# Attention's output: mixed values loaded without their empty rows, biases as one row added during attention

### Which function is being tuned?

```python
# x: (32, 64, 256) f32; ctx: (32, 1601, 256) f32; 16 heads of 16
def xattn(x_q, x_k, x_v, W_Q, b_Q, W_K, b_K, W_V, b_V, W_O, b_O):
    Q, K, V = (x_q @ W_Q + b_Q), (x_k @ W_K + b_K), (x_v @ W_V + b_V)   # each split into heads
    attn = softmax(Q K^T / sqrt(16))
    return (attn @ V, heads joined) @ W_O + b_O

x = x + xattn(layernorm(x), ctx, ctx, ...)
x = x + ssm(layernorm(x), ...)            # selective scan over the 64 latents
x = x + experts(layernorm(x), ...)        # 8 experts, 2 for each token
```

### What was edited?

The scratch's columns are reordered, so that head groups 0 and 2 stand in its first half and 1 and 3 in its second. `attention_output` loads only the 16 rows of values of each head, with eight DMAs a chunk where one was, so that the 256 features fill two tiles of 128 rows; the multiply, the mixed tile and the product with `W_O` go by two tiles where they went by four. Both biases become one row: `W_O`, `b_V` and `b_O` are loaded in the first block, `b_V W_O` is projected behind the queries and added to `b_O`, and GpSimd adds that row to `x_tok` in sixteen operations during attention's batches 2 to 5. The matrix that selects the rows of the inverse is made by VectorE from the identity, in four copies. Some semaphores are shared between stages.

```diff
 load_constants, sync engine
+            sp.dma_start(s.wo[:, :, :], d.W_O.rearrange("(a p) n -> p a n", p=P)).then_inc(s.o_loaded, 16)
+            sp.dma_start(s.bv[:, :], column_tiles(d.b_V), allow_slow_non_contiguous=True).then_inc(s.o_loaded, 16)
+            sp.dma_start(s.bo[:, :], d.b_O.rearrange("(a n) -> a n", a=1).to_broadcast([P, DIM])).then_inc(s.o_loaded, 16)
             for c in range(2):
                 load_context(sp, d, s, 0, c)
 normalize_and_project_queries
+            dve.wait_ge(s.o_loaded, 48)                                  # dve_end
+            nc.vector.tensor_copy(bv_wide[:, :, :], s.bv[:, :].rearrange("p (g a) -> p g a", a=1)
+                                  .to_broadcast([P, KD, P])).then_inc(bv_widened, 1)
+            dve.wait_ge(bias_projected, 1)
+            nc.vector.tensor_tensor(s.bo[:, :], s.bo[:, :], banks[0][:, 0:DIM], ALU.add)
+        def project_bias(pe):                                            # after the last chunk of queries
+            pe.wait_ge(s.o_loaded, 48)
+            pe.wait_ge(bv_widened, 1)
+            pe.wait_ge(copied, KD * LN_GROUPS - 3)
+            for g in range(KD):
+                last = nc.tensor.matmul(banks[0][:, 0:DIM], bv_wide[:, g, :], s.wo[:, g, :],
+                                        start=(g == 0), stop=(g == KD - 1))
 attention, GpSimd
+                if 2 <= b < 2 + LN_GROUPS:
+                    add_bias((b - 2) * GT, (b - 1) * GT)     # x_tok[:, t, :] += bo, tile by tile
 attention_output
-                sp.dma_start(mixed[:, batches, :, :].rearrange("p b g l -> p b (g l)"),
-                             d.mixed.rearrange("b p n -> p b n")[:, batches, :]).then_inc(mixed_loaded[c], 16)
+                for half in range(2):
+                    for j in range(HPG):
+                        first = half * SIDE + j * HD
+                        sp.dma_start(mixed[first:first + HD, batches, :],
+                                     d.mixed.rearrange("b p n -> p b n")[32 * j:32 * j + HD, batches,
+                                                                         half * P:(half + 1) * P]) \
+                            .then_inc(s.group_loaded[c], 16)
-        def add_values_bias(act, c): ...
-        def act_start(act): ...
-            nc.gpsimd.memset(row_of[:, :, :], 0.0).then_inc(row_of_made, 1)
-            nc.gpsimd.affine_select(out=row_of[:, :, :], ...)
-            nc.gpsimd.tensor_tensor(s.x_tok[:, :, :], s.x_tok[:, :, :], ...)
                 for i in range(PAIR):
-                    last = nc.tensor.matmul(spread[t % SPREAD_RING][:, i, :],
-                                            row_of[:, 4 * b:4 * b + 4, :].rearrange("p j i -> p (j i)"), inverse[:, :],
-                                            start=True, stop=True)
+                    for half in range(2):
+                        last = nc.tensor.matmul(spread[t % SPREAD_RING][half * SIDE:(half + 1) * SIDE, i, :],
+                                                row_of[:, 4 * b:4 * b + 4, :].rearrange("p j i -> p (j i)"),
+                                                inverse[:, half * P:(half + 1) * P],
+                                                start=True, stop=True, skip_group_check=True)
         def project(pe, c):
-            pe.wait_ge(biased, G * (c + 1))
             for t in range(CT * c, CT * (c + 1)):
+                pe.wait_ge(divided, t + 1)
...
-                for g in range(G):
+                for g in range(KD):
+        def make_rows(c):
+            rows = slice(c * 4 * CB, (c + 1) * 4 * CB)
+            nc.vector.tensor_copy(row_of[:, rows, :], s.ident[:, rows].rearrange("p (q a) -> p q a", a=1)
+                                  .to_broadcast([P, 4 * CB, HD])).then_inc(row_of_made, 1)
         def dve_before(dve, c):
             if c == 0:
+                make_rows(0)
+                make_rows(1)
                 dve.wait_ge(sums_loaded, 16)
                 nc.vector.reciprocal(inverse[:, :], inverse[:, :]).then_inc(inverted, 1)
+                make_rows(2)
+                make_rows(3)
                 divide(dve, 0)
...
-            dve.wait_ge(bias_added, 1)
```

More of the change, by code:

```diff
@@ L42, in place, with mixed_column @@
     return (g % 2) * 4 + (g // 2) * 2 + pair % 2
+def mixed_column(g):
+    return ((g % 2) * 2 + g // 2) * LATENTS
 def column(h):
@@ L64 @@
 VW = HD + 1
+TOKENS_LOADED, MIXED_LOADED, RESULTS_LOADED = 16, 16 * 9, 16 * 10
 class Names:
@@ L218, in load_x @@
                 sp.dma_start(s.x_tok[:, tiles, :], d.x.rearrange("(t p) d -> p t d", p=P)[:, tiles, :]) \
-                    .then_inc(s.x_loaded[g], 16)
+                    .then_inc(s.group_loaded[g], 16)
             load_x(0)
@@ L252, in normalize_and_project_queries @@
         tile_mask = ctx.enter_context(nc.sbuf_tensor("tile_mask", [P, HPM], F32))
+        bv_wide = ctx.enter_context(nc.sbuf_tensor("bv_wide", [P, KD, P], F32))
+        bv_widened = ctx.enter_context(nc.semaphore("bv_widened"))
+        bias_projected = ctx.enter_context(nc.semaphore("bias_projected"))
         banks = [ctx.enter_context(nc.psum_tensor(f"q_bank{i}", [P, BANK], F32)) for i in range(4)]
@@ L277, in dve_before @@
         def dve_before(dve, g):
-            dve.wait_ge(s.x_loaded[g], 16)
+            dve.wait_ge(s.group_loaded[g], TOKENS_LOADED)
         def dve_end(dve):
@@ L289, in dve_end @@
                 nc.vector.memset(v[:, :, :, HD:VW], 1.0)
+            dve.wait_ge(s.o_loaded, 48)
[10 more added lines that the diff above has]
+                                        start=(g == 0), stop=(g == KD - 1))
+            last.then_inc(bias_projected, 1)
         def pe_after(pe, c):
@@ L302, in pe_after @@
                 last.then_inc(projected, 1)
+            if c == LN_GROUPS - 1:
+                project_bias(pe)
         def act_after(act, c):
@@ L474, in _, with add_bias @@
                 split(0, c)
+            def add_bias(first, last):
+                for t in range(first, last):
+                    nc.gpsimd.tensor_tensor(s.x_tok[:, t, :], s.x_tok[:, t, :], s.bo[:, :], ALU.add)
             prepare(0, 0)
@@ L670, in mix @@
                         last = nc.tensor.matmul(
-                            acc[32 * j:32 * j + VW, par * DIM + g * LATENTS:par * DIM + (g + 1) * LATENTS],
+                            acc[32 * j:32 * j + VW,
+                                par * DIM + mixed_column(g):par * DIM + mixed_column(g) + LATENTS],
                             s.values[par][0:rows, t, h, :], p[0:rows, column(h):column(h) + LATENTS],
@@ L722, in sem @@
             return ctx.enter_context(nc.semaphore(name))
-        G = HEADS // 4
         SPREAD_RING, OUTS_RING = 2, 3
@@ L728, in attention_output @@
         CT = BANK // P
[L729 to L736, removed]
-        outs = [ctx.enter_context(nc.psum_tensor(f"o_outs{i}", [P, BANK], F32)) for i in range(OUTS_RING)]
[L738 to L744, removed]
+        NCH = TOK // BANK
+        mixed = sb("mixed_b", [P, BATCH, KD * LATENTS])
+        mixed_T = sb("mixed_T", [P, KD, TOK])
+        row_of = sb("row_of", [P, P, HD])
+        inverse = sb("inverse", [P, DIM])
+        spread = [ctx.enter_context(nc.psum_tensor(f"o_spread{i}", [P, PAIR, KD * LATENTS], F32)) for i in range(SPREAD_RING)]
+        outs = [ctx.enter_context(nc.psum_tensor(f"o_outs{i}", [P, BANK], F32)) for i in range(OUTS_RING)]
+        sums_loaded, row_of_made = sem("o_sums_loaded"), sem("row_of_made")
+        inverted, spread_done, divided = sem("o_inverted"), sem("o_spread_done"), sem("o_divided")
+        projected, added = sem("o_projected"), sem("o_added")
         def sp_start(sp):
@@ L750, in sp_start @@
                 batches = slice(c * CB, (c + 1) * CB)
-                sp.dma_start(mixed[:, batches, :, :].rearrange("p b g l -> p b (g l)"),
-                             d.mixed.rearrange("b p n -> p b n")[:, batches, :]).then_inc(mixed_loaded[c], 16)
-            load_ssm_weights(sp, d, s)
-        def add_values_bias(act, c):
-            act.wait_ge(divided, CT * (c + 1))
-            for g in range(G):
-                part = mixed_T[:, g, c * BANK:(c + 1) * BANK]
-                nc.scalar.activation(part, part, ACT.Identity, bias=bv[:, g:g + 1]).then_inc(biased, 1)
@@ L779, in pool_start @@
+            load_ssm_weights(sp, d, s)
         def pool_start(pool):
             clear_ssm_weights(nc, pool, s)
-            nc.gpsimd.memset(wo[:, :, :], 0.0).then_inc(cleared, 1)
-            nc.gpsimd.memset(bv[:, :], 0.0).then_inc(cleared, 1)
-            nc.gpsimd.memset(row_of[:, :, :], 0.0).then_inc(row_of_made, 1)
[L784 to L791, removed]
         def spread_inverses(pe, c):
+            pe.wait_ge(row_of_made, c + 1)
             for t in range(CT * c, CT * (c + 1)):
@@ L799, in spread_inverses @@
                     b = PAIR * t + i
-                    last = nc.tensor.matmul(spread[t % SPREAD_RING][:, i, :],
```

(45 more changed lines are left out.)

### Where does the old version spend its time?

The page is one execution under the profiler, slowest core; times in us unless marked ns, Lnnn a source line. Parts: engine busy times, 40 slices in busy tenths (PEclk is TensorE's granted clock), DMA queues, the critical chain, the costliest instruction groups (busy, mean ns, idle before and its releaser), DMA issues. The chain is left out here.

```text
span 2454.1 us, 65059 instructions
## 1 busy us (share of the span) xinstructions
PE 2254.3 (92%) x28672; PEld 1852.3 (75%) x28672; DVE 1537.6 (63%) x2661; ACT 1161.9 (47%) x1605; POOL 875.4 (36%) x637
## 2 busy tenths in 40 slices
PE   5999999999999999999999978967999999399994
PEld 3899999999999999998999966433444447299994
DVE  4555556565655556555555524277998985688885
ACT  2455555555555555555555533634444441165651
POOL 2221222222122222222222120127988982155551
PEclk8999999999999999999999988876565658599997
DMA  2111111111111111111111020014321220556664
GB/s 87 42 46 38 47 44 45 40 42 50 38 45 46 39 46 38 53 38 45 40 45 46 18 79 25 5 54 119 91 65 52 62 55 1 189 197 223 217 224 130
DMA packets 128381, 172.24 MB, mean 70 GB/s; under 512 B 17457, under 2 KB 108593, under 8 KB 127938
## 3 DMA queue, kind: packets, MB, share of 16 engines
q1 hardware_dynamic: 118290, 151.41, 20.6%
q0 software_dynamic: 4416, 12.06, 1.5%
q10 hardware_dynamic: 5392, 4.59, 0.6%
HBM read 128.05 MB, written 23.20 MB: 62 GB/s over the span
## 5 line engine op out<-in xcount | busy, mean ns | idle before, releaser
L503 DVE TENSOR_REDUCE max_part<-work 128x1 f32<-128x384 f32 (+1 forms) x1024 | 539.1, 570 | 239.3 <-PE work L631 215.9
L566 ACT ACTIVATE probs<-scores 128x1024 f32<-128x1024 f32 (+1 forms) x416 | 423.7, 1027 | 397.5 <-PE scores L656 381.9
L463 POOL TENSOR_TENSOR ctx_lo<-ctx_whole,ctx_hi 128x768 fp32r<-128x768 f32 (+1 forms) x128 | 232.1, 1814 | 1035.1 <-DVE ctx_hi L486 1027.3
L498 DVE SCALAR_TENSOR_TENSOR keys_lo<-work,bk,keys_hi 128x384 fp32r<-128x384 f32 (+1 forms) x256 | 162.6, 635 | 263.6 <-ACT keys_hi L545 263.6
L1161 POOL TENSOR_TENSOR xn_T<-delta_rep,xn 128x1024 f32<-128x1024 f32 x128 | 299.2, 2359 | 73.0 <-ACT xn L1178 37.0
L621 PE MATMUL work<-wv_hi,ctx_hi 128*128 128x256 f32 (+1 forms) x832 | 243.0, 292 | 2.0
L650 PE MATMUL scores<-q_hi,keys_hi 64*128 64x256 f32 (+1 forms) x1664 | 241.9, 283 | 0.0
L650 PE MATMUL scores<-q_lo,keys_hi 64*128 64x256 f32 (+1 forms) x1664 | 237.3, 277 | 0.0
L650 PE MATMUL scores<-q_hi,keys_lo 64*128 64x256 f32 (+1 forms) x1664 | 237.3, 277 | 0.0
L670 PE MATMUL acc<-probs,values 128*17 128x64 f32 x13312 | 230.5, 220 | 4.0 <-ACT probs L566 4.0
L621 PE MATMUL work<-wv_hi,ctx_lo 128*128 128x256 f32 (+1 forms) x832 | 233.7, 281 | 0.0
(11 more groups left out here) (230 smaller groups left out, 4809.7 us busy)
## 6 DMA issues: line engine op xcount, KB each, us to landing
xs<-in_w_T SPq DMA_DIRECT2D x46, 1024.0 KB, 7.1
ctx_whole<-in_ctx_T SPq DMA_DIRECT2D x96, 384.0 KB, 3.2
delta_rep<-delta SPq DMA_DIRECT2D x256, 64.0 KB, 2.0
ctx_whole<-in_ctx_T SPq DMA_DIRECT2D x32, 449.0 KB, 3.4
scratch_mixed<-mixed ACTq DMA_DIRECT2D x32, 128.0 KB, 1.7
mixed_b<-scratch_mixed SPq DMA_DIRECT2D x4, 1024.0 KB, 13.4
scratch_z<-z SPq DMA_DIRECT2D x16, 256.0 KB, 2.3
zg<-scratch_z SPq DMA_DIRECT2D x16, 256.0 KB, 3.1
```

What stands on the lines that cost most here:

```text
L463: nc.gpsimd.tensor_tensor(ctx_lo[c][:, :, 0:n], s.ctx_whole[c % 2][:, :, 0:n], ctx_hi[c][:, :, 0:n].bitcast(F32), ALU.subtract).then_inc(l ...
L498: nc.vector.scalar_tensor_tensor(keys_lo[par][:, m, start:start + n], bank[:, 0:n], s.bk[:, m:m + 1], keys_hi[par][:, m, start:start + n]. ...
L503: nc.vector.reduce_max(max_part[par][:, place(pair), c:c + 1], bank[:, 0:CHUNKS[c][1]], AX) \
L566: nc.scalar.activation(probs[slot][0:rows, :], scores[slot][0:rows, :], ACT.Exp, scale=1.0 / HD ** 0.5).then_inc(exp_done, 1)
```

### How long did it take before?

| what | before |
|---|---|
| time, median of 3 | 2461.84 us (2460.69 to 2464.84) |
| profiled execution: its own time, its span | 2455.81 us, 2454.1 us |
| mean granted clock of TensorE | 0.896 |
| TensorE matmuls busy | 2254.3 us (92%) |
| VectorE busy | 1537.6 us (63%) |
| ScalarE busy | 1161.9 us (47%) |
| GpSimd busy | 875.4 us (36%) |
| attention output's block, first to last instruction | about 1455.5 to 1527.4 us of the span |

### What happened to the run time?

New time over old: 0.9958, so close to no change.

The changed kernel took 2453.12 us, the median of 6 runs (2451.66 to 2457.76), against 2463.12 us for the kernel before in 6 runs: a ratio of 0.9958, 95% interval 0.9947 to 0.9969. The profiled execution took 2451.66 us, its span is 2449.9 us, and TensorE's mean granted clock 0.891.

A forecast was written before the change was run, and what follows sets the result against it. Bound: attention's output chain, where engines wait for one another and TensorE carries most. About 19 us leave it, the front adds about 1.8 and 1.2: net 16, less 2 for TensorE's clock, gives 2448 us, range 2440 to 2456.

The forecast's parts named there:

- The projection: Attention's output block: two products a tile for four halve 29.4 us to 14.7, of which 11 us counted as gain.
- The matrix on VectorE: Start of attention's output chain: selecting matrix made on VectorE instead of GpSimd, so TensorE's first spread starts about 5 us earlier.
- ScalarE's bias pass: Between multiply and projection, 10.2 us in four parts; only the first exposed, with GpSimd's addition wait about 3 us saved.
- the wait for GpSimd's long addition: Output block: wait for GpSimd's addition to all tokens, counted as exposed; with the bias pass's first part about 3 us.
- the sum of 19 us: Attention's output chain: savings from projection, matrix on VectorE, and bias pass with GpSimd wait, together about 19 us.
- The 2 us for slower stretches of TensorE's clock: Deduction of 2 us from the net gain of 16 us, for slower stretches of TensorE's clock.
- The front: Before attention: three more SyncE issues cost about 1.8 us; bias row's products and addition behind last query projection about 1.2.
- GpSimd's sixteen additions fall into its idle time.: GpSimd's sixteen additions were claimed to fall into its idle time, with no cost entered in the sum.
- The danger named: Output block: 32 small loads for 4, at a microsecond each, delay state-space weights 8 to 16 us; time about 2463 us.
- the range: Whole kernel's predicted time: 2440 to 2456 us around 2448 us.

### Why the forecast came near, and the steps of it that failed

The forecast was 14 us faster, 2448 us; measured were 10 us, 2453.1 against 2463.1. The main cause of the gain is attention's output block, which got shorter by 19.4 us (72.15 to 52.72 in the traces), and within it the halved projection. The main reason that only 10 us arrived is GpSimd's sixteen additions of the bias row, which gave back 6.6 us during attention.

*The projection, forecast at 11 us of the 14.7 that halve.* Right, slightly small. With every product of the projection done twice the block grew by 12.4 us and the whole kernel was back at the time before (2464.19 us, ratio 0.9993, interval 0.9977 to 1.0008). TensorE's products stood in the open between VectorE's multiplies and additions in each chunk: the additions waited 15.9 us for them before and 8.8 after.

*The matrix on VectorE, forecast at 5 us.* Right in mechanism, larger than its worth. TensorE's first spread comes 4.04 us after the block's start for 9.74, 5.7 us earlier; but with the matrix made by GpSimd again the block grew by only 3.5 us. From the first spread to the first projection the changed kernel takes 8.4 us, and 5.7 with GpSimd's matrix: it starts earlier into multiplies that wait for their loads (1.68 us ahead of the first) and into a stretch at a granted clock of 0.50 for 0.73. How the two share the difference is open.

*ScalarE's bias pass and the wait for GpSimd's long addition, forecast at 3 us together.* This step failed, as neither was exposed. With a pass of four activations a chunk put back, 9.1 us in all, the block took 52.15 us, no longer than without it (52.0 to 52.7 in three profiles): it ran beside the spreads or a chunk ahead of the projection. VectorE's first addition did wait 2.25 us for GpSimd in the kernel before (1.23 in a second profile), but TensorE's projection of that chunk ran through until 1481.40 us meanwhile, and the chunk's last addition followed it at 1481.44. In place of these 3 us came a gain that the forecast had not counted: narrower spreads and multiplies. With the matrix by GpSimd in both, the way from the first spread to the first projection takes 9.1 us in the kernel before and 5.7 with the change. That is 3.4 us, read from traces and not from a run of its own; 12.4, 3.5 and 3.4 make about the 19.4. So the sum of 19 us was near by luck in this part.

*The 2 us for slower stretches of TensorE's clock.* They are there, but inside the 19.4: the 64 products take 17.4 us where half of the former 29.4 is 14.7. Sixteen of them took 3.72 us at a granted clock of 0.99 and 5.33 at 0.69, in the second chunk, after TensorE had waited 3.74 us for a multiply.

*The front, forecast at 3 us.* Measured 2.3 (2.3 to 3.3 in five profiles with this front): 1.96 us at the end of the first block, forecast at 1.8, and 0.35 behind the queries, forecast at 1.2. The size was near, the reason given, the number of SyncE's issues, was not it: with the three loads issued by ScalarE the block ended at the same time (first statistics at 11.55 us for 11.49), and SyncE's other issues took longer. The Trainium skill's page "DMA: Bandwidth & Descriptors", section "Issuing engines are not separate DMA queues", has it that DMAs run on the same 16 engines whichever engine starts them, and that starting them on several engines saves only the starting engine's time. The trace fits the first part, as a load of weights still issued by SyncE landed 9.8 us after its issue beside ScalarE's loads and 7.5 us without them, and not even the saving showed: SyncE was rid of 2.77 us of issues (1.53 + 0.58 + 0.66) and finished no earlier.

*"GpSimd's sixteen additions fall into its idle time."* This is the step whose failure cost most; the forecast put them at nothing. GpSimd is busy for about a third of the span, but its idle time lies where it waits for VectorE's part of the context's split (some 7 and 13 us at a time), and the additions were put where it has little: between a batch's last split and the masks of the next batch's queries, for which TensorE's maxima wait. Four additions are 2.84 us; slack took up the first 1.2 us (2.84 less 1.61), and TensorE idled 1.61 us for the rest in each of four batches, which took 44.8 us for 43.2. With the additions behind the masks these batches were back at 43.19 us, the output block began 6.8 us earlier, and the kernel took 2444.81 us (ratio 0.9924, interval 0.9895 to 0.9953). The Trainium skill's page "Perfetto Trace Analysis", section "Tensor Engine Instruction (MATMUL, LD_WEIGHTS)", calls the queues of VectorE, ScalarE and GpSimd "strict FIFO". The trace agrees: the first of the masks' instructions starts at 226.18 us, right at the end of the additions, though what it reads had long been there.

*The danger named, that 32 small loads would hold the chain.* They did not, beyond those 1.68 us and less for the second chunk. They take 16.35 us to issue, 0.51 us each and not one, and the weights of the next layer, issued behind them until 1488.9 us, are not wanted before 1516.9.

So the time fell into the range although the additions cost 6.6 us that the forecast did not have: the block gained 19.4 us where the forecast, less the 2 for the clock, had 17, and the range held the rest.

Still open is the scan behind, 5.7 us longer in the changed kernel's profile than in the first of before, at a granted clock of 0.56 for 0.58. A second profile of the kernel before had it 3.4 us longer than the first, so that part of it at least belongs to the execution; whether the change moves the rest was not settled. The medians leave little room for it: the stretches up to there account for 10.7 us, and 10.0 were measured.

### What carries over to other kernels?

Work put on a lightly used engine is free only at the right place in that engine's order: look for the instruction that follows it there and for who waits on that one, and move the work behind it. Among stages that take turns, doubling one suspected cost, or putting one pass back, tells more than their busy times: here 14.6 us more of products in a doubled projection lengthened the block by 12.4 us, and 9.1 us of activations put back by nothing, since they ran ahead of their user. A wait that the profile names, such as the 2.25 us for GpSimd here, counts only if no later wait of the same chain would have ended at the same time anyway.

### What did the runs show of the hardware that was not expected?

SyncE's DMA issues are not of a fixed length: the same load of 256 KB took 0.69 and 0.70 us to issue in two profiles of the kernel before, from 0.57 to 1.89 us in five profiles with the changed kernel's first block, and 1.99 us with three other loads issued from ScalarE beside it. The scan, whose instructions the change does not touch, took from 343.5 to 349.5 us over eight profiles, with TensorE's mean granted clock in it between 0.58 and 0.56; the two profiles of the kernel before alone lie 3.4 us apart.
